# Three score-maximum banks instead of four, two output banks instead of one, and the probability sums made in two wide additions per head

### Which function is being tuned?

```python
h = _layernorm(x) * (1 + ca) + sa
x = x + ga * attention(h)          # 16 query heads of 32, one shared key and value head, causal
h = _layernorm(x) * (1 + cb) + sb
x = x + gb * network(h)            # Hadamard transform, 2048 wide gated network, Hadamard transform
# attention:
scores = jnp.einsum('bqhd,bkd->bhqk', q, k) / HEAD_DIM ** 0.5
scores = jnp.where(causal[None, None], -jnp.inf, scores)
attn = jax.nn.softmax(scores, axis=-1)
out = jnp.einsum('bhqk,bkd->bqhd', attn, v)
```

### What was edited?

Four edits in the attention:

1. **Banks.** The side ring has three banks (3, 4, 5) and item p waits for item p-3. Weighing has two banks (6 and 7), used in turn by even and odd heads, so `weigh(H, 0)` waits for the copy of head H-2.
2. **Additions on POOL.** u3 to u6 are added, u7 no longer. One addition of 1024 columns makes u3+u5 and u4+u6 side by side, after the exponential of u6, and one of 512 adds these two. Both stand ahead of the mask of u7. The sum has one buffer instead of two.
3. **The table.** The key-4 blocks that left the sum have ones products of their own, and more ones products of the first query half stand in part 0.
4. **Semaphores** follow: ACT's exponential of u3 and later waits for the first addition of the head before only. The weight fold's loads have one set of semaphores for each kind.

```diff
-SUMMED_UNITS = (4, 5, 6, 7)
+SUMMED_UNITS, SUM_AFTER = (3, 4, 5, 6), 7
 WEIGHED = [
...
-     (3, "sum", ((0, 0), ("all", 4))), (0, "sum", (("all", 7),))],
+     (0, "sum", (("all", 7),)), (1, "sum", (("all", 6),)), (2, "sum", (("all", 5),)), (3, "sum", (("all", 4),))],
...
-PART_BANKS = (2, 7)
+PART_BANKS = (6, 7)
...
-    SLOTS_SCORE, SLOTS_SIDE = 3, 4
-    score_bank, side, obank = banks[:, 0:3, :], banks[:, 3:7, :], banks[:, 7, :]
+    SLOTS_SCORE, SLOTS_SIDE = 3, 3
+    score_bank, side, obank = banks[:, 0:3, :], banks[:, 3:6, :], banks[:, 6:8, :]
...
-                nc.scalar.activation(oraw[:, H % 2, :], obank, ACT.Copy).then_inc(o_copied, 1)
+                nc.scalar.activation(oraw[:, H % 2, :], obank[:, H % 2, :], ACT.Copy).then_inc(o_copied, 1)
...
-                        act.wait_ge(summed, (H - 1) * len(SUMMED_UNITS) + min(max(u - 3, 1), len(SUMMED_UNITS)))
+                        act.wait_ge(summed, 2 * (H - 1) + 1)
...
-            def add_unit(H, u):
-
-                i, into = SUMMED_UNITS.index(u), pr[:, PR_SLOTS - 2 + H % 2, :]
-                pool.wait_ge(exped, H * NU + u + 1)
...
-                nc.gpsimd.tensor_tensor(into, into if i else pr[:, probs_slot(H, u - 1), :], pr[:, probs_slot(H, u), :], ALU.add).then_inc(summed, 1)
+            def sum_first(H):
+
+                pool.wait_ge(exped, H * NU + SUMMED_UNITS[-1] + 1)
+                if H:
+                    pool.wait_ge(pv_done, H * PARTS_OF_HEAD)
+                first, second = (pr[:, probs_slot(H, u):probs_slot(H, u) + 2, :] for u in SUMMED_UNITS[::2])
+                nc.gpsimd.tensor_tensor(pr[:, PR_SLOTS - 2:PR_SLOTS, :], first, second, ALU.add).then_inc(summed, 1)
+                pool.wait_ge(summed, 2 * H + 1)
+                nc.gpsimd.tensor_tensor(pr[:, PR_SLOTS - 2, :], pr[:, PR_SLOTS - 2, :], pr[:, PR_SLOTS - 1, :], ALU.add).then_inc(summed, 1)
...
-                for u in range(NU):
+                for u in TRIANGLES:
+                    if u == SUM_AFTER:
+                        sum_first(H)
...
-                    if H:
-                        pe.wait_ge(o_copied, H)
+                    if H >= 2:
+                        pe.wait_ge(o_copied, H - 1)
...
-                    pe.wait_ge(summed, (H + 1) * len(SUMMED_UNITS))
+                    pe.wait_ge(summed, 2 * (H + 1))
```

More of the change, by code:

```diff
@@ L420, in phase @@
     small_in, had_ready = sem("ffn_small_in"), sem("had_ready")
-    across_in, fold_in = sem("across_in"), [sem(f"fold_in{n}") for n in range(FOLD_RING)]
+    across_in, raw_in, again_in = sem("across_in"), [sem(f"raw_in{n}") for n in range(FOLD_RING)], [sem(f"again_in{n}") for n in range(FOLD_RING)]
     fold_hi, fold_out = sem("fold_hi"), [sem(f"fold_out{n}") for n in range(2)]
@@ L1122, in _ @@
                     add_bias(b - 1, tiles[0])
-                for u in range(NU):
+                for u in TRIANGLES:
+                    if u == SUM_AFTER:
+                        sum_first(H)
                     if tiles and u == BIAS_UNIT:
                         add_bias(b - 1, tiles[1])
-                    if u in TRIANGLES:
-                        pool.wait_ge(exped, H * NU + u + 1)
-                        first, count, step = TRIANGLES[u][0], len(TRIANGLES[u]), TRIANGLES[u][-1] - TRIANGLES[u][0]
-                        triangles = pr_blocks(probs_slot(H, u) * HALF + first, step, count)
-                        nc.gpsimd.affine_select(out=triangles, in_=triangles, compare_op=ALU.is_ge, fill=0.0, base=0,
-                                                pattern=[[0, count], [1, P]], channel_multiplier=-1).then_inc(masked, 1)
-                    if u in SUMMED_UNITS:
-                        add_unit(H, u)
+                    pool.wait_ge(exped, H * NU + u + 1)
+                    first, count, step = TRIANGLES[u][0], len(TRIANGLES[u]), TRIANGLES[u][-1] - TRIANGLES[u][0]
+                    at = probs_slot(H, u) * HALF + first
+                    triangles = pr_blocks(at, step, count)
+                    nc.gpsimd.affine_select(out=triangles, in_=triangles, compare_op=ALU.is_ge, fill=0.0, base=0,
+                                            pattern=[[0, count], [1, P]], channel_multiplier=-1).then_inc(masked, 1)
             gain_bias(B - 1)
@@ L1763, in fold_tile @@
                 else:
-                    pe.wait_ge(fold_in[i % FOLD_RING], 16 * ((FT + i) // FOLD_RING + 1))
+                    pe.wait_ge(again_in[i % FOLD_RING], 16 * (i // FOLD_RING + 1))
                     r = side_slot(key)
@@ L1894, in down @@
                     if g == 0:
-                        for r in range(1, SLOTS_SIDE):
+                        for r in (1, 2):
                             side_drained(pe, r)
@@ L1954, in block @@
                 if kt == "all":
-                    return (PR_SLOTS - 2 + H % 2) * HALF + (qt - PAIRS) * P
+                    return (PR_SLOTS - 2) * HALF + (qt - PAIRS) * P
                 u, col = BLOCKS_AT[kt, qt]
@@ L1978, in weigh @@
                     moving = pr_blocks(places[0], places[-1] - places[0], len(places))
-                    out = obank[row * HD:(row + 1) * HD, first * P:(first + len(places)) * P]
+                    out = obank[row * HD:(row + 1) * HD, H % 2, first * P:(first + len(places)) * P]
                     last = nc.tensor.matmul(out.rearrange("p (a n) -> p a n", n=P), weights, moving, start=row not in begun, stop=part == 1 and last_of[row] == i)
```

23 lines of the change are left out of this document (9 added, 14 removed).

### What does the profiler show before the change?

One profiled execution on the slowest core, in us unless ns is written; L12 is line 12 of the kernel. 1 busy time (PEld: TensorE's weight loads), 2 busy tenths in 40 slices (PEclk: granted clock), 3 DMA queues, 4 the chain that ended last, 5 costly groups with the idle time before them and its releaser, 6 DMA issues.

```text
span 1919.6 us, 37924 instructions
## 1 busy us (share of the span) xinstructions
PE 1866.0 (97%) x14016; PEld 1555.7 (81%) x14016; DVE 1359.2 (71%) x3207; ACT 849.3 (44%) x1591; POOL 557.9 (29%) x653
## 2 busy tenths in 40 slices
PE   6999999999999999989999999999999999999998
PEld 3677777777777676668888789999999999999997
DVE  4788787878786676845558786676776666767655
ACT  4467655765576644642223433323323333333221
POOL 2466676667665564550100010100100100001000
PEclk8899999999999999989999999999999999999999
DMA  7432343333334656445359888788797787887884
GB/s 235 136 99 74 103 109 112 99 102 104 112 97 123 189 164 218 156 139 188 125 184 388 306 331 303 282 316 317 292 349 285 291 336 290 306 329 296 321 300 163
DMA packets 118703, 416.08 MB, mean 217 GB/s; under 512 B 26349, under 2 KB 39917, under 8 KB 104313
## 3 DMA queue, kind: packets, MB, share of 16 engines
q1 hardware_dynamic: 106856, 363.27, 55.4%
q10 hardware_dynamic: 11664, 50.40, 6.9%
HBM read 318.16 MB, written 61.10 MB: 198 GB/s over the span
## 4 chain that ended last, share of the span: by engine, by line
PE 48%; DVE 5%; ACT 2%; DMA 1%; POOL 1%; issue 1%; SPq 0%; DVEq 0%; ACTq 0%; POOLq 0%
PE banks L1812 23%; PE banks L1902 16%; PE banks L1682 8%; POOL probs L1114 1%; DVE ln_stats L1256 1%; PE banks L1778 1%; PE banks L1772 1%; DMA upgate_items_dram<-items_ring 1%; DVE x_normed L1268 1%; PE banks L1980 0%; DVE y L1381 0%; DMA upgate_raw<-in_w_ug 0%; ACT silu_gate L913 0%; ACT y_split L898 0%; ACT L913 0%
## 5 line engine op out<-in xcount | busy, mean ns | idle before, releaser
L1114 POOL TENSOR_TENSOR probs<-probs 128x512 f32<-128x512 f32 x256 | 341.6, 1334 | 196.9 <-ACT probs L1009 174.7
L1902 PE MATMUL banks<-d_ring,y_split 128*128 128x512 f32 x1536 | 379.0, 393 | 1.9 <-DVE y_split L1401 1.9
L1009 ACT ACTIVATE probs<-banks 128x512 f32<-128x512 f32 x576 | 308.5, 597 | 108.7 <-PE banks L1948 102.1
L1902 PEld LDWEIGHTS banks<-d_ring,y_split 128*128 128x128 f32 x1536 | 282.8, 189 | 57.3 <-DVE y_split L1401 2.1
L1812 PE MATMUL banks<-h_t_split,items_ring 128*128 128x256 f32 x2280 | 321.0, 283 | 1.9 <-DVE both L1358 1.9
L1812 PEld LDWEIGHTS banks<-h_t_split,items_ring 128*128 128x128 f32 x2280 | 299.0, 191 | 13.7 <-ACT h_t L824 4.0
L1736 PE MATMUL banks<-k_stack,q_stacks 96*128 96x512 f32 (+3 forms) x768 | 249.5, 369 | 11.8 <-DMA q_stacks<-q_split 5.3
L1948 PE MATMUL banks<-q_stacks,k_stack 98*128 98x512 f32 (+3 forms) x768 | 253.2, 372 | 5.0 <-DMA q_stacks<-neg_max_rows 3.2
L1812 PE MATMUL banks<-input_sums,items_ring 128*128 128x256 f32 x1710 | 236.2, 283 | 0.0
L1143 POOL TENSOR_TENSOR x_normed<-h_t 128x512 f32<-128x512 f32 x6 | 7.9, 1312 | 776.5 <-ACT h_t L831 776.5
L1812 PEld LDWEIGHTS banks<-input_sums,items_ring 128*128 128x128 f32 x1710 | 218.9, 192 | 0.0
(11 more groups left out here) (179 smaller groups left out, 2605.0 us busy)
## 6 DMA issues: line engine op xcount, KB each, us to landing
items_ring<-upgate_items_dram SPq DMA_DIRECT2D x94, 1792.0 KB, 7.3
d_ring<-down_split_dram SPq DMA_DIRECT2D x128, 512.0 KB, 8.1
q_stacks<-q_split SPq DMA_DIRECT2D x192, 128.0 KB, 2.7
upgate_raw<-in_w_ug SPq DMA_DIRECT2D x32, 512.0 KB, 4.5
upgate_items_dram<-items_ring ACTq DMA_DIRECT2D x8, 1792.0 KB, 7.2
upgate_items_dram<-items_made ACTq DMA_DIRECT2D x8, 1792.0 KB, 7.2
x<-in_x SPq DMA_DIRECT2D x32, 256.0 KB, 3.0
o_group<-o_and_sums SPq DMA_DIRECT2D x256, 32.0 KB
```

The lines of the kernel that those rows point to most:

```text
L1009: nc.scalar.activation(pr[:, probs_slot(H, u), :], score_bank[:, at % SLOTS_SCORE, :], ACT.Exp, scale=SCALE).then_inc(exped, 1)
L1114: nc.gpsimd.tensor_tensor(into, into if i else pr[:, probs_slot(H, u - 1), :], pr[:, probs_slot(H, u), :], ALU.add).then_inc(summed, 1)
L1902: last = nc.tensor.matmul(acc[:, t, :], ys[s][:, a, t * P:(t + 1) * P], dr[g % D_RING][:, m, :], start=(f == 0 and a + m == 0), stop=(f == ...
```

### What were the times without the change?

| | |
|---|---|
| median of 3 runs | 1921.46 us (1921.42 to 1924.59) |
| the profiled execution's own time | 1921.46 us |
| its span in the profile | 1919.6 us |
| busy shares of the span: PE, PEld, DVE, ACT, POOL | 97%, 81%, 71%, 44%, 29% |
| 60 to 860 us (attention): PE, DVE, ACT, POOL busy | 780.3, 608.7, 483.9, 495.7 us of 800 |
| 860 to 1919 us (network): PE, DVE, ACT, POOL busy | 1046.2, 720.3, 339.7, 47.3 us of 1059 |

### What was expected?

PE was taken to bound the kernel, busy 780.3 of 800 us in the attention. Table 13.9 plus ring 29.2 minus POOL 0.3 made 42.8 us, on 1921.5 giving 1964.3 us; eight in ten: 1942 to 1984.

### Did it help?

Slower: a run takes 2.3% more time than it did.

The changed kernel takes 1966.81 us (median of 4 runs, 1965.46 to 1968.29). The kernel before takes 1921.79 us (1921.42 to 1924.59), now over four runs. The ratio is 1.0231, with a 95% interval of 1.0213 to 1.0249: slower by 45 us. The forecast was 1964 us, and the range of 1942 to 1984 holds the time.

The account below looks back on a forecast made before the run.

Parts of the forecast that it names:

- the ring's holds: Side ring in the attention: items waiting for p-3 cost 29.2 us in all, bounds 10 to 40.
- The table: Part 0: one block more per row, 0.22 us in each of 64 heads, 13.9 us; part 1 stays 1.65.
- The ring in plain and output heads and behind query products: Maxima held per head: 0.22 us plain, 0.37 with output projections, 0.47 behind a query product.
- the late heads: Seven heads where DVE is late: part 0's growth of 0.22 us leaves a hold of 0.25, 1.8 us together.
- Max 4 needs top, which ACT has read by then.: Plain heads: max 4 meets no wait of its own, so the hold stays 0.22 us late in all.
- The hold behind the keys and values: Max 3 waits for the bank ACT reads; max 4 0.48 us late; 3.8 us over three batches with following heads.
- POOL: Additions: wide one 2.57 us, masks in time with 0.4 us of cover; last two heads together -0.3 us.
- some 1.5 us back: Head 62's part 1, where PE waits for POOL: two fewer instructions give back some 1.5 us.
- 1.2 us more: Head 63: the late start of POOL's additions costs some 1.2 us.
- grow to 0.4 us: Sign in the changed profile: DVE's L1182 takes about 0.4 us, while L1183 stays at 0.17.
- Rival A: POOL's second addition takes the port before DVE's L1183 in some 35 heads: 31 us more, 1996 us; 7%.
- The second output bank: Part 0's wait for the output copy: the second bank removes no wait, 0 us.

Follow-up runs that it names:

- e2: The kernel before with three side banks instead of four and nothing else: 1962.16 us, ratio 1.0232.
- e3: The kernel before with three side banks and the freed bank as a second output bank: 1961.28 us, ratio 1.0239.
- e4: The kernel before with one block more in each row of part 0, those blocks done twice: 1927.01 us, ratio 1.0049.
- e6: The changed kernel with POOL's second addition cut to 32 columns in heads n 9 to 12 of the first three batches: 1967.98 us, ratio 1.0244.
- e5: The changed kernel with three POOL additions of 512 columns in place of the wide one and the second: 1956.38 us, ratio 1.0191.

### Why the prediction came out right, and which of its steps missed

**Which side, and by how much.** Right: 42.8 us forecast, 45 measured in the medians and 48.2 in the profiled pair. The mechanism that was forecast, the ring's holds on top of one block, is what e2, e3 and e4 show. But the closeness of the number is in part luck, as errors of both signs cancel: the heads with turned rows, keys and values and folds came out some 12 us above their forecasts, heads 7 and 8 and the last five some 7 us below.

**The table.** Right in its price: 0.22 us a block, part 0 1.87 us. Part 1 went from 1.65 to 1.66. (64 times 0.22 is 14.1, not 13.9.) Wrong in its count: by the heads of e4 it is 9.3 us in 41 heads and next to nothing in 13, the late ones and those behind key and value products among them.

**The ring in plain and output heads and behind query products.** The mechanism was right, and the lag of 0.06 us too. The size was short by what a held product loses with its weight load: 0.22 us forecast for a plain head and 0.36 measured alone, 0.37 and 0.52 in heads with output projections. Behind query products 0.47 forecast, 0.49 measured. In the late heads 0.25 forecast, 0.46 measured.

**"Max 4 needs top, which ACT has read by then."** This failed in heads 49 and 57, where folds and a query product meet. PE's and ACT's timelines in head 49 after the change:

```profile
679.58 0.27 PE L1742 MATMUL banks<-ident,neg_max 128*16 128x128 f32 x1 [0.43 <-DVE q_split L1190]
...
683.09 0.50 PE L1735 MATMUL banks<-k_stack,q_stacks 96*128 96x512 f32 x1 [0.98 <-ACT neg_max_rows L775]
...
682.30 0.60 ACT L806 ACTIVATE fold_split<-banks 128x512 f32<-128x512 f32 x1 [2.19 <-PE banks L1761]
...
682.79 0.25 ACT L775 ACTIVATE neg_max_rows<-banks 16x128 fp32r<-16x128 f32 x1
```

Top waits 0.43 us for the bank of the query product, and a maximum waits 0.98 us for top's bank, whose reader `neg_max_rows` stands in ACT's program behind the copy of a fold. With four banks that maximum waited only 0.50 us. In head 57 it is 1.06 us, where it was 0.59. Head 49 gains 1.68 us, where 0.89 was forecast, and e2 gives 1.43 of it to the ring. The prediction read each hold against the bank's old reader and took the reader's time from the old trace; here the reader itself came later because of an earlier hold, and its engine's order passed that on.

One more hold was not in its list at all. In heads 13, 29 and 45 the product behind the query product (L1681) waits 0.43 us for that one's bank. The hold behind the keys and values was in the list and came as forecast: 0.83 us, where PE idled 0.35 before. These heads gain 1.68 us, where 0.70 was forecast; the 0.43 us is a part of what was missing, and the rest isn't broken down.

**The ring as a whole.** e2 costs some 44 us, or by the heads of its trace 42.4 us. Take from it the lock (8.5 us: nine heads at 1.63 less 0.69), and 2.8 us of its own in heads 3 and 4, which lie higher in its trace than in e3's; give back the 3.1 us of the last two rows of the table and take off the 1.2 us by which the first part 1 started later. Then the holds themselves are about 33 us, against 29.2 forecast. This is an estimate, and a low one: it takes the whole 0.94 us of each longer instruction as lost to PE, which no run shows for e2. If only half of it was, as after the change, the holds are some 37 us.

**POOL.** The wide addition takes 2.38 us at the median, not 2.57, and the masks of a plain head were in time with more cover than forecast; no plain head waits for POOL. At the end, "some 1.5 us back" in head 62's part 1 and "1.2 us more" in head 63's both came as waits. PE's last part 1 before and after:

```profile
838.85 0.64 PE L1980 MATMUL banks<-probs,values 128*32 128x128 f32 x14 [1.43 <-POOL probs L1130]
```

```profile
887.24 0.64 PE L1979 MATMUL banks<-probs,values 128*32 128x128 f32 x14 [2.68 <-POOL probs L1131]
```

The idle time grew by 1.25 us there, and the 1.77 us of the earlier trace rows are gone. Yet the last period is 8.69 us and was 9.46, and the clock was lower before (below), so what POOL costs in time at the end isn't shown. **Missed** was the effect of the additions on DVE outside L1182 and L1183: 3.4 us at `h_t_split` (e6) and some 2.8 us around the keys (e5) after the change. A term for them stands nowhere in the sum. The prediction had the lock in its hands and looked for it at two small instructions only. L1183, now L1182, stayed at 0.17 us at the median, as forecast. L1182, now L1181, did not grow to 0.4 us; its median fell from 0.28 to 0.22, as the wide addition is shorter than forecast and nearly over by then. Rival A named the right mechanism at the wrong instruction, and it was nearer than the 0.08 us that the prediction saw. DVE and POOL in the plain head after the change:

```profile
452.77 0.17 DVE L1182 SCALAR_TENSOR_TENSOR neg_max<-max_all,neg_max 128x8 fp32r<-128x8 f32 x1
...
452.79 1.31 POOL L1113 TENSOR_TENSOR probs<-probs 128x512 f32<-128x512 f32 x1
```

DVE is 0.02 us ahead. In the 41 heads where the two starts lie within 0.6 us of each other DVE is always first, by 0.01 to 0.02 us. The order was right, and no run tried what would turn it round.

**The second output bank, and the network.** Nothing, as forecast (e3; the windows above).

**Clock.** Not in the prediction at all. In its profiled execution the kernel before lost some 2 us in heads 7 and 8 that no other profiled kernel of this study lost. PE's timeline there, and windows (columns as in the earlier trace rows, the clock is third from the end), before:

```profile
138.92 0.38 PE L1743 MATMUL banks<-ident,neg_max 128*16 128x128 f32 x1 [1.56 <-DVE neg_max L1183]
...
135.00:140.00 5.00, 3.44 (x29) 2.27 (x22) 4.56 (x20) 2.94 (x6) 4.03 (x7) 0.87 0.41 92
140.00:144.00 4.00, 4.00 (x43) 2.80 (x43) 2.17 (x4) 1.19 (x2) 1.27 (x1) 0.50 0.01 2
...
825.00:830.00 5.00, 3.23 (x19) 2.18 (x21) 3.19 (x4) 4.09 (x8) 4.68 (x6) 0.50 0.00 0
```

and after:

```profile
130.00:160.00 30.00, 28.18 (x356) 20.99 (x349) 25.18 (x74) 21.64 (x41) 16.85 (x23) 1.00 0.26 59
```

PE idles 1.56 us for the negated maxima, and then TensorE is granted 0.50, its lower level of 1.2 GHz, to about 145 us. After the change this idle time is not there and the clock stays at 1.00. At the end of the attention the clock is lower before, too: 0.50 from 825 to 834 us, after 10 us in which PE was busy for 7.84. After the change it is 0.79 from 873 to 878 us, 0.89 from 878 to 884 and 1.00 in the rest of 860 to 892. Heads 60 to 64 take 2.0 us less; how much of that is the clock and how much POOL no run separates. It is not the change that is needed for this: e4, with one block more and nothing else, is shorter as well, by 1.8 us in heads 7 and 8 and by 0.9 us in heads 60 to 64. No experiment isolated the waiting, so what keeps the lower clock away stays open. Other kernels have it elsewhere: e6 in heads 20, 21, 36 and 37, and e2 in heads 3 and 4, which lie 2.8 us higher there than in e3.

### What carries over to other kernels?

When a ring loses a bank, count for each item how long its wait for the item n-1 places back is, add what a held product loses with its weight load (here 0.1 to 0.15 us) to each hold on the matrix engine, and follow a hold into the next reader of the ring before reading the next wait from the old trace. Before changing when POOL works, list every DVE instruction with two SBUF inputs, not only the one seen to suffer, and look at how near it is to being issued behind a POOL instruction: 0.2 us decided about 0.8 us of DVE's time, half of which reached PE. Where a total can't tell an effect of a few us, the periods of heads of one kind can, since they agree within 0.05 us (the turned rows) as long as the clock is the same; look at the clock of a head before reading its period.

### What was not expected of the hardware?

- A product that waits for a semaphore has its weight load behind the wait as well. Loads at 445.36 and 445.96 are recorded together with their matmuls, while a free one is loaded 0.23 us ahead (421.45 and 421.68), and the maxima behind held ones stand 0.58 to 0.60 us apart instead of 0.47 to 0.55. The Trainium skill, "TensorE: Matmul & The Clock Gate", section "Step-by-step: what each phase is for", has the next tile's weights loading while the present tile's matmul runs. The trace agrees for the free product and shows that the held one loses it. No run here changed the load alone, so the 0.14 us of a plain head is read from the trace and not isolated.
- One and the same pair of a DVE and a POOL instruction takes 0.69 and 1.81 us in one order, 1.47 and 1.31 in the other, with the issues 0.03 us apart in the first case and 0.39 in the second.
- An addition of 1024 columns on POOL takes 2.38 us and two of 512 take 2.72 with the gap between them, so one wide one saves 0.34 us.
